# A decoder layer in three stages on one core: the borders between its stages and the opening of its attention reordered

**Profiler page.** The page is one execution under the profiler, slowest core; times in us unless marked ns, Lnnn a source line. Parts: engine busy times, 40 slices in busy tenths (PEclk is TensorE's granted clock), DMA queues, the critical chain, the costliest instruction groups (busy, mean ns, idle before and its releaser), DMA issues. The chain is left out here.

```text
span 2303.4 us, 38297 instructions
## 1 busy us (share of the span) xinstructions
PE 2174.9 (94%) x13202; PEld 1917.7 (83%) x13202; DVE 1385.9 (60%) x2533; ACT 991.9 (43%) x2080; POOL 487.3 (21%) x474
## 2 busy tenths in 40 slices
PE   5999999999999999998687979999999999999998
PEld 4888888887888887887476759999999999999997
DVE  5666665556655566666366745425666666666466
ACT  3444444445444454444362221214666566665111
POOL 1222232223222222232123400740000000000451
PEclk9999999999999999999798989999999999999999
DMA  5233232222322121111433442755888888888675
GB/s 223 98 108 100 95 108 73 73 73 74 110 73 73 58 69 55 64 46 54 126 117 111 155 151 92 288 209 162 292 275 267 283 274 276 271 280 272 222 242 197
DMA packets 194883, 356.43 MB, mean 155 GB/s; under 512 B 9857, under 2 KB 128769, under 8 KB 184961
## 3 DMA queue, kind: packets, MB, share of 16 engines
q1 hardware_dynamic: 184576, 322.01, 43.0%
q0 software_dynamic: 10240, 33.56, 4.2%
HBM read 255.92 MB, written 91.23 MB: 151 GB/s over the span
## 5 line engine op out<-in xcount | busy, mean ns | idle before, releaser
L80 PE MATMUL attn_bank<-weights_w,weights_xt 128*128 128x512 f32 x768 | 310.1, 404 | 14.3 <-DVE attn_qk L675 5.0
L81 PE MATMUL attn_bank<-weights_w,weights_xt 128*128 128x512 f32 x768 | 303.8, 396 | 0.0
L82 PE MATMUL attn_bank<-weights_w,weights_xt 128*128 128x512 f32 x768 | 303.1, 395 | 0.0
L903 POOL TENSOR_TENSOR attn_rms<-attn_sums,all_neg_half 128x4 f32<-128x4 f32 x128 | 135.8, 1061 | 746.7 <-DVE attn_sums L671 746.7
L561 ACT ACTIVATE attn_probs<-attn_bank,attn_neg_max 128x256 f32<-128x256 f32 x256 | 119.3, 471 | 300.4 <-DVE attn_neg_max L694 300.4
L80 PE MATMUL moe_gate<-moe_hT,moe_g_w 128*128 (+1 forms) x736 | 208.6, 283 | 8.2 <-DMA moe_hT<-xt_scratch 8.2
L80 PE MATMUL moe_up<-moe_hT,moe_u_w 128*128 (+1 forms) x736 | 210.1, 286 | 0.7 <-DVE moe_u_w L2384 0.7
L2191 POOL DMA_INDIRECT all_rows<-slot_out,moe_slot x64 | 68.1, 1064 | 668.2 <-DMA slot_out<-moe_y 611.0
L82 PE MATMUL moe_gate<-moe_hT,moe_g_w 128*128 (+1 forms) x736 | 208.6, 283 | 0.0
L81 PE MATMUL moe_gate<-moe_hT,moe_g_w 128*128 (+1 forms) x736 | 208.5, 283 | 0.0
L82 PE MATMUL moe_up<-moe_hT,moe_u_w 128*128 (+1 forms) x736 | 207.6, 282 | 0.0
(11 more groups left out here) (329 smaller groups left out, 5704.8 us busy)
## 6 DMA issues: line engine op xcount, KB each, us to landing
moe_d_raw<-in_w_down SPq DMA_DIRECT2D x48, 768.0 KB, 5.8
moe_g_raw<-in_w_gate SPq DMA_DIRECT2D x48, 704.0 KB, 5.8
moe_u_raw<-in_w_up SPq DMA_DIRECT2D x48, 704.0 KB, 5.6
moe_hT<-xt_scratch SPq DMA_DIRECT2D x32, 1024.0 KB, 5.9
weights_xt<-xt_scratch SPq DMA_DIRECT2D x31, 1024.0 KB, 6.4
slot_rows<-attn_zeros SPq DMA_DIRECT2D x24, 1024.0 KB, 8.6
moe_x_rows<-slot_rows SPq DMA_DIRECT2D x32, 512.0 KB, 5.8
slot_out<-moe_y SPq DMA_DIRECT2D x32, 512.0 KB, 6.5
```

What stands on the lines that cost most here:

```text
L80: nc.tensor.matmul(out, a_hi, b_lo, start=start, stop=False)
L81: nc.tensor.matmul(out, a_lo, b_hi, start=False, stop=False)
L82: return nc.tensor.matmul(out, a_hi, b_hi, start=False, stop=stop)
L903: nc.gpsimd.tensor_tensor(rms[:, n, :], sums[:, n, :], neg_half[:, 0:HG], ALU.pow).then_inc(rms_ready, 1)
```

**Old kernel.**

| what | before |
|---|---|
| median of 3 runs | 2306.51 us |
| the profiled execution, own time | 2305.17 us |
| its span | 2303.4 us |
| TensorE busy | 2174.9 us (94%) |
| VectorE busy | 1385.9 us (60%) |
| ScalarE busy | 991.9 us (43%) |
| GpSimd busy | 487.3 us (21%) |
| attention's 128x512 matmuls, mean of one | 404 ns |
| granted TensorE clock, 1060 to 1070 us (attention's rounds) | 1.00 |
| granted TensorE clock, 1100 to 1110, 1120 to 1130, 1240 to 1250 us | 0.66, 0.66, 0.69 |
| granted TensorE clock, 1370 to 1380 us (first expert step) | 0.53 |

**Task.**

```python
x = x + attn(layernorm(x))        # q,k,v = x@wq, x@wk, x@wv (16 heads of 128); rms-normed q, k
                                  # softmax(q k^T) v, then @ wo
x = x + xattn(layernorm(x), ctx)  # per head Q = x Wh, K = V = ctx Wh; scores summed over the batch,
                                  # times a decay mask; A = max(|.|, 1); O = A V
                                  # Y = norm(O)*gamma + beta; (relu(x @ wg_w) * Y) @ wo_w
x = x + ffn(layernorm(x))         # 16 experts, 4 chosen of softmax(x @ router); silu(x g) * (x u) @ d
                                  # plus sigmoid(x @ sg) * shared expert
```

**Modification.** In the opening, W_q and W_k are split in four blocks each and the first projections wait block by block; three low blocks of W_k are made on GpSimd; a projection's squares are taken as soon as it is done; W_o is split in round 0. The last attention round gets an order of its own, with the output projection cut by head and put between the heads. The contexts and the first head's weights of retention are loaded during the last attention rounds, into the place of the raw weights; out_w is loaded during the heads part; the first two tiles of the mixing part get their scale and shift on VectorE instead of GpSimd. The end of the mixing part is reordered, and the flip of the logits, their softmax exponentials and the loads of the first expert step (hT, gate weights) change places across the border to the experts.

```diff
 # attention: opening, TensorE
+                    if isinstance(j, int) and j == 0 and n == 0:
+                        pe.wait_ge(wq_first, e + 1)
+                    if isinstance(j, int) and j == 0 and n == 1:
+                        if e < EC - 1:
+                            pe.wait_ge(wk_first, e + 1)
+                        else:
+                            pe.wait_ge(wk_last, 1)
...
             def first():
                 first_flip(0)
                 first_flip(1)
+                pe.wait_ge(first_lo, 1)
+                project(0, 0)
+                project(0, 1)
                 pe.wait_ge(first_lo, 2)
-                for n in range(6):
-                    if n < 2:
-                        pe.wait_ge(w_first, n + 1)
+                project(0, 2)
+                first_flip(2)
+                first_flip(3)
+                for n in range(3, 6):
                     project(0, n)
-                    if n == 0:
-                        first_flip(2)
-                        first_flip(3)
...
 # attention: rounds, and opening on ScalarE
-            body(0, 0, 0, ln="all")
+            body(0, 0, 0, refill="o", ln="all")
...
+                first_weights(0)
                 first_high(0)
                 first_high(1)
-                for c in range(2):
-                    act.wait_ge(raw_first[c], 16)
-                    nc.scalar.activation(w[:, c, HI, :], w_raw[:, c, :], ACT.Copy).then_inc(w_first_hi, 1)
+                first_weights(1)
+                square(0, 0)
+                square(0, 1)
+                for q in range(QUARTERS):
+                    split_hi(-1, 2, q)
+                square(0, 2)
                 first_high(2)
                 first_high(3)
-                act.wait_ge(ones_ready, 1)
+                square(0, 3)
...
 # attention: opening, GpSimd
+                first_deviation(0)
+                for q in range(QUARTERS - 1):
+                    part = slice(q * HG * D, (q + 1) * HG * D)
+                    pool.wait_ge(w_first_hi, QUARTERS + q + 1)
+                    nc.gpsimd.tensor_tensor(w[:, 1, LO, part], w_raw[:, 1, part], w[:, 1, HI, part],
+                                            ALU.subtract).then_inc(wk_first, 1)
+                inverse_rms(0, 0)
+                first_deviation(1)
...
 # attention: last round, TensorE
+            def final_body(i, k):
+                score(i, 0)
+                score(i, 1)
+                flip_probs(i, 0)
+                score(i, 2)
+                weigh(i, 0)
+                flip_probs(i, 1)
+                score(i, 3)
+                output_part(i, 0)
+                weigh(i, 1)
+                turn(i, k, 0)
+                flip_probs(i, 2)
+                output_part(i, 1)
+                weigh(i, 2)
+                turn(i, k, 1)
+                flip_probs(i, 3)
+                output_part(i, 2)
+                weigh(i, 3)
+                output_part(i, 3)
...
 # rounds with ln == "second" (ScalarE; VectorE alike)
-                if ln == "second":
+                pT_high(i, 3)
+                if ln == "second" and more:
                     turned_high(k, 1)
-                pT_high(i, 3)
                 oT_high(i, 3)
+                if ln == "second" and not more:
+                    turned_high(k, 1)
...
 # SyncE, in the last rounds of attention
+            sp.wait_ge(w_ready, quarters(G - 1, 0))
+            sp.dma_start(hw_raw[:, :], head_w[0, :, :]).then_inc(contexts_early, 16)
+            for n in range(EC):
+                sp.dma_start(early_context(rows, n), ctxT[0, :, n * 512:(n + 1) * 512].rearrange(
+                    "d (c n) -> d c n", c=4)).then_inc(contexts_early, 16)
...
 # heads part: SyncE
-                load_hw(0)
-                load_ctx(0, 0)
-                load_ctx(0, 1)
                 sp.wait_ge(kept[0], kept[1])
                 load_turned(0, chunk_in[0])
-                load_ctx(0, 2)
-                load_ctx(0, 3)
...
+                sp.wait_ge(gw_ready, EC)
+                sp.dma_start(w_raw[:, :, :], out_w.rearrange("(c p) n -> p c n", p=P)).then_inc(w_loaded, 16)
...
 # mixing part: SyncE, VectorE, end on TensorE
+                sp.wait_ge(w_ready, EC)
+                for it in range(3):
+                    sp.dma_start(raw[:, :, it * P:(it + 1) * P], sh_gate[0, :, :, it * P:(it + 1) * P]).then_inc(
+                        early["gate"][it], 16)
...
+                sp.wait_ge(parts_stored, 32 * (NT // 2 - 3))
+                sp.wait_ge(gated, NT)
+                flat = wide[:, :, :, :].bitcast(F32).rearrange("p l c n -> p (l c n)")
+                sp.dma_start(flat[:, 0:2 * EC * TS], xt_dram[0, :, :, :, :].rearrange("p l c s -> p (l c s)")).then_inc(
+                    early["x"], 16)
...
+                out_w_low(0)
+                dve.wait_ge(affine_loaded, 32)
+                scaled(0, 0)
+                scaled(1, 1)
+                out_w_low(1)
+                dve.wait_ge(rstd_ready, 1)
+                shifted(0, 0)
+                gate_y(0, 0)
...
-                ln_flip(NT - 4, 0)
                 flip(NT - 1, 1)
                 out(NT - 2, 0)
+                out(NT - 1, 1)
+                ln_flip(NT - 4, 0)
                 ln_flip(NT - 3, 1)
-                out(NT - 1, 1)
...
-                route_logits(NB - 1)
-                pe.wait_ge(logit_copied, NB)
-                pe.wait_ge(added, NT)
-                for t in range(NT):
-                    last = nc.tensor.transpose(out_bank[0][:, t * W:(t + 1) * W], logitsT[:, t * P:(t + 1) * P],
-                                               ident[0:W, 0:W])
-                last.then_inc(logit_flipped, 1)
+                route_logits(NB - 1, 0, 2 * P)
+                route_logits(NB - 1, 2 * P, 4 * P)
...
 # experts: SyncE, TensorE, ScalarE
-            load_gate_part(0, g_part_loaded[0])
-            load_x(0, 0, None)
-            load_gate_part(1, g_part_loaded[1])
-            load_gate_part(2, g_loaded)
             load_w(0, 0, None, w_up, u_raw, u_loaded, u_ready)
...
+            flip_logits()
             runs(pe, step, lambda n: n == RANK_STEP)
...
+            act.wait_ge(logits_step, 3)
+            nc.scalar.activation(exp_logits[:, :, :], exp_logits[:, :, :], ACT.Exp).then_inc(exp_done, 1)
+            nc.scalar.activation(exp_gate[:, :], logits[:, :, XP], ACT.Exp, scale=-1.0).then_inc(exp_done, 1)
+            nc.scalar.preload_act_table(ACT.Silu)
             weights_high(0, 0, u_loaded, u_raw, u_w, up_done, u_hi)
```

More of the change, by code:

```diff
@@ L160, in attention @@
         out_bank = [bank[4], bank[6]]
+        end_bank = bank[0:2]
         turn_bank = [bank[7], bank[6]]
@@ L305, in keep, with load_first_x @@
                     sp.wait_ge(turned_kept, 32 * k + 32)
-            for q in range(READY):
+            def load_first_x(q):
                 tiles = slice(2 * q, 2 * q + 2)
@@ L310, in _ @@
                     x_first[q], 16)
-                if q < 2:
-                    sp.dma_start(w_raw[:, q, :], wqkv[0, q, :, :]).then_inc(raw_first[q], 16)
+            load_first_x(0)
+            for c in range(2):
+                sp.dma_start(w_raw[:, c, :], wqkv[0, c, :, :]).then_inc(raw_first[c], 16)
+            load_first_x(1)
+            load_raw(-1, 2)
             sp.dma_start(scale_in[:, 0:1], q_scale.rearrange("(p a) -> p a", a=1)).then_inc(scales_loaded, 16)
             sp.dma_start(scale_in[:, 1:2], k_scale.rearrange("(p a) -> p a", a=1)).then_inc(scales_loaded, 16)
-            load_raw(-1, 2)
+            load_first_x(2)
             load_raw(-1, 3)
@@ L454, in output, with output_part @@
                     last.then_inc(out_done, 1)
+            def output_part(i, u):
+                pe.wait_ge(oT_ready, HG * i + (u + 1))
+                if u == 0:
+                    pe.wait_ge(w_ready, quarters(G - 1, 0))
+                    pe.wait_ge(v_ready, 2 * i + 2)
+                for tile in range(2):
+                    toks = slice(tile * P, tile * P + P)
+                    cols = slice(u * E, (u + 1) * E)
+                    last = matmul3(nc, end_bank[tile][:, :], oT[:, u, HI, toks], oT[:, u, LO, toks],
+                                   w[:, 3, HI, cols], w[:, 3, LO, cols], u == 0, u == HG - 1)
+                    if u == HG - 1:
+                        last.then_inc(out_done, 1)
+            def final_body(i, k):
[17 more added lines that the diff above has]
+                output_part(i, 3)
             def body(i, b, g, more=True, refill=None, last=False, ln=None):
@@ L710, in oT_low, with add_output @@
                                         ALU.subtract).then_inc(oT_ready, 1)
-            def add_output(i, b, tile):
+            def add_output(i, b, tile, banks):
                 dve.wait_ge(out_done, 2 * i + (tile + 1))
                 rows = x[:, bass.ds(b * 2 + tile, 1), :].rearrange("p a e -> p (a e)")
-                nc.vector.tensor_tensor(rows, out_bank[tile][:, :], rows, ALU.add).then_inc(added, 1)
```

(134 more changed lines are left out.)

181 lines of the change are left out of this document (83 added, 98 removed).

**Forecast.** The prediction took TensorE to bound the kernel inside its stages and stand still at four seams; terms of 8 + 5 + 5 + 8 + 6 + 1 = 33 us off 2306.5 gave 2273 us, range 2258 to 2289.

**After the run.** New time over old: 0.9841, so faster.

The changed kernel takes 2267.66 us (median of 4 runs, 2266.67 to 2268.57) against 2306.38 us for the kernel before in the same comparison (4 runs, 2303.23 to 2306.58): 38.7 us less, a ratio of 0.9841 with a 95% interval of 0.9826 to 0.9855. The profiled execution took 2268.57 us, its span is 2266.7 us.

The account below looks back on a forecast made before the run.

Parts of the forecast that it names:

- Opening: First projections: waits for W_q's split and scaled rows mostly go, half-clock matmuls come back; 8 us.
- worst case: Opening and seams: W_o's splits delay exponentials, GpSimd's W_k halves the second projection, waits shift to transfers; 2313 us; slower, chance 0.03.
- Rounds 25 to 30: Late attention: pT halves made earlier in the last eight rounds give 1 us.
- End of attention: Last attention round: 18 of 24 output matmuls go into gaps between heads, at 0.40 us each or less; about 5 us.
- Start of retention: Retention's start: split contexts already in SBUF, 12.7 us of waits affected, queries still wait for turned rows; 5 us.
- Heads to mixing: Border into mixing: the 7.0 us wait for the first gated row goes and the clock keeps up; 8 us.
- Mixing to experts: Border into experts: waits for hT (8.2 us) and most for xn (5.2 us) go, up weights and last stores limit; 6 us.

**Why the forecast total held and several of its terms didn't.**

The forecast was 33 us off, 2273 us with a range of 2258 to 2289; measured were 2267.66 us, 38.7 us off. The main cause is the one it named: TensorE stood still at the borders between the stages, and the change lets it work there. TensorE's busy time hardly moved (2174.9 to 2172.7 us) while the span fell by 36.7 us, so the time in which it stood still fell from 128.5 to 94.0 us. Five parts have each been taken back alone, and the stretch they act on lengthened: by 6.0 us for the order at the end of the mixing part, 6.5 us for the early loads of the experts, 5.2 us for the early contexts, 4.8 us for pT (the transposed softmax weights) ahead of the turned rows (normalised rows, transposed and stored for a later round) in rounds 25 to 30, 3.5 us for outputs put into the gaps of the last round. Of these, the last doesn't show in the total (2269.11 us, 2265.45 to 2272.01). The edits of the opening weren't taken back alone. But the terms came out very unlike the forecast; that their errors nearly cancelled in the sum is luck.

- **Opening, forecast 8 us: 2.1 us one round later.** The forecast took it that the waits for the split of W_q and for scaled rows would go, and that nothing would be lost for it. The opening itself gave 9.9 us at the first score: the waits of 4.9 us for W_q and 4.5 us for scaled rows fell to 0 and 1.5 us. The step that failed was to count the move of W_o's split into round 0 as free. SyncE's next load of raw weights waits for that split, and the store of the first turned rows stands behind it in SyncE's program. It went out at 59.2 us with its data ready at 50.5 us; ScalarE waited 6.8 us for it, ahead of the next pT, and TensorE 6.6 us for that pT. The store landed 8.0 us after its issue, and under 4 us where the load isn't in front of it, so the load's traffic held it up too. Round 0 gave back 9.3 us. With that load moved behind round 4 and nothing else changed the kernel took 2261.53 us and round 0 got 7.3 us back. The forecast's worst case did say that W_o's splits might hold up the first round, but by way of its exponentials, not of a store; what the splits do besides is 2.0 us at most.
- **Rounds 25 to 30, forecast 1 us: 4.8 us.** The forecast set 1 us for pT halves made earlier in the last rounds, and this term was mis-sized. It hung on a wait for a store again: the high half of the second turned rows waits until the first has left its buffer, and before the change the last head's pT stood behind it on ScalarE in every one of these rounds. TensorE waited 0.7 to 0.9 us for pT in each, 4.9 us in all six, in the trace of the kernel before, and the forecast didn't multiply that wait by the rounds. With the turned rows put back ahead of pT in these rounds they took 202.0 us, as before, and not 197.2 us.
- **End of attention, forecast 5 us: 8.4 us.** The forecast counted only the 18 output matmuls put into gaps. They give 3.5 us: with all outputs behind the last head this stretch took 20.9 us instead of 17.4 us. The other 4.9 us were left out of the sum. In that run 2.7 us of them lie ahead of the first output matmul and 2.3 us in the outputs themselves, at a granted clock of 1.00, where the kernel before had 0.64 behind a wait of 3.5 us for the last head's pT. That wait stood in the trace, and the forecast passed over it. That it went because turned rows no longer stand ahead of pT in the last round is argued from ScalarE's order; it wasn't tried alone.
- **Start of retention, forecast 5 us: 8.5 us.** The forecast let less than half of the 12.7 us of waits for contexts go, as the queries still wait for turned rows. The early contexts gave 5.2 us: loaded at the start of the stage, the waits of 8.5 and 3.4 us came back, and this stretch took 28.4 us instead of 23.2 us. The rest, 3.3 us, is open: the other edits of the start weren't tried alone, and the stretch scatters between 22.1 and 24.8 us in kernels that share them.
- **Heads to mixing, forecast 8 us: 3.8 us.** The step that the wait of 7.0 us for the first gated row goes and the clock stays up failed in its second half. That wait fell to 0.5 us, but the first output then waits 2.3 us for out_w's third and fourth low blocks, and the clock is at 0.66 in the 5 us after it. These blocks (the low halves of out_w's split) took 2.84 us for two (VectorE's timeline below) while GpSimd worked on y, the rows it scales and shifts; the first two took 0.69 us each.
- **Mixing to experts, forecast 6 us: 13.0 us.** The forecast took the waits for hT (8.2 us) and most of those for xn (5.2 us) to go, bounded by the up weights' landing and the last stores. It was counted too low by half: 6.2 us came ahead of the first routing matmul, and with the old order of the last flips and outputs put back that stretch took 86.6 us instead of 80.5 us; 6.9 us came behind it, and with hT and the gate weights loaded at the experts' start 6.5 of them went. The bound named, the stores that must land, was real: the experts' first matmul still waited 3.3 us for the stage to end, and the last stores landed 0.5 us ahead of it.

In the experts 2.5 us were given back (39.2 to 36.7 us), where the expert steps themselves are unchanged. Of the last 12 matmuls of the kernel, nine ran at half clock in this execution (0.66 granted from 2257 to 2262 us) and all at full clock in that of before: some 1.5 us; the rest, 1 us, accrues over the steps. The heads part took 1.3 us longer than before in this profile and 0.1 to 0.9 us less than before in all six variants, so that loss looks like scatter of one execution. What sets these small shifts wasn't tried.

VectorE's timeline after, the four low halves of out_w and the two operations beside the last pair; then GpSimd's, which is at y during the last two; then the stretch of the new wait and the one behind it (busy us of each engine, granted clock, DMA share, GB/s):

```profile
1207.56 0.69 DVE L1818 TENSOR_TENSOR mix_ow<-all_raw,mix_ow 128x512 fp32r<-128x512 f32 x1
...
1211.16 0.69 DVE L1818 TENSOR_TENSOR mix_ow<-all_raw,mix_ow 128x512 fp32r<-128x512 f32 x1
...
1215.98 0.68 DVE L1834 TENSOR_TENSOR mix_wyT<-mix_flip,mix_wyT 128x512 fp32r<-128x512 f32 x1
1216.59 2.84 DVE L1818 TENSOR_TENSOR mix_ow<-all_raw,mix_ow 128x512 fp32r<-128x512 f32 x2
1219.35 0.68 DVE L1829 SCALAR_TENSOR_TENSOR all_wy<-mix_gate,all_y 128x512 f32<-128x512 f32 x1
```

```profile
1215.86 1.35 POOL L1942 TENSOR_TENSOR all_y<-all_y,mix_beta_b 128x512 f32<-128x512 f32 x1
1217.17 1.71 POOL L1940 TENSOR_TENSOR all_y<-all_y,mix_gamma_b 128x512 f32<-128x512 f32 x1
1218.96 1.63 POOL L1942 TENSOR_TENSOR all_y<-all_y,mix_beta_b 128x512 f32<-128x512 f32 x1
```

```profile
1215.00:1220.00 5.00, 2.73 (x14) 2.09 (x13) 4.96 (x6) 0.60 (x1) 4.84 (x4) 1.00 0.54 169
1220.00:1225.00 5.00, 5.00 (x16) 3.92 (x16) 2.12 (x4) 0.00 (x0) 3.16 (x3) 0.66 0.01 2
```

**What to carry to other kernels.**

Before work is moved, list what waits for its end on every engine, the engine that issues the transfers included: a load that waits for the moved work holds up the transfers behind it in the same queue, first by its wait and then by its traffic, here 7.3 us for one load. Then read the gain off the starts of the same instructions in both traces, seam by seam; a total that comes out right can hide a term that was given back. A wait of under 1 us that comes back in every round is worth as much as a long one at a border: here 0.8 us in each of six rounds, 4.8 us.

**What the runs showed of the hardware.**

SyncE issued in the order of its program here: a semaphore wait ahead of one load delayed an unrelated store whose data were ready by 8.7 us (50.5 to 59.2 us). The Trainium skill, page "Perfetto Trace Analysis", section "Per-engine timelines", draws this: the semaphore wait of an HWDGE transfer (the kind that SyncE issues) is spent in the issuing sequencer, which is free for the next instruction only after that. The trace agrees. The store then took 8.0 us to land beside 1.5 MB of loads issued just ahead of it, and under 4 us in the kernel before and with the 1 MB load moved away.

Two VectorE subtractions of 128x512 with both inputs in SBUF (the on-chip memory) took 2.84 us beside GpSimd's multiplications and additions of the same size, where each took 0.69 us beside GpSimd's powers of a few columns. In the kernel before the same four took 1.42 and 1.74 us beside GpSimd's work on y and 0.68 us each once it had ended. VectorE operations of that size right around the slow pair, each with one input in PSUM (the memory that matmuls write), took 0.68 us beside the same GpSimd work. The Trainium skill, page "SBUF — State Buffer", section "Who interferes with whom", says that a VectorE instruction with two SBUF inputs contends with a GpSimd instruction that reads SBUF, and one with at most one SBUF input (outside the modes that use both ports) does not; the port pair that they share is "an exclusive lock". The trace agrees in kind: VectorE lost about as much as one GpSimd instruction lasts (2.84 less twice 0.69 is 1.5 us, and those last 1.35 to 1.71 us).

TensorE's clock fell behind these waits and cost more there: after the 2.3 us wait for out_w it was granted 0.66 over 5 us, that is the lower of its two levels (1.2 and 2.4 GHz) for most of the stretch; after the 6.6 us wait in round 0, 0.62 from 70 to 75 us, where with the raw weight load moved behind round 4 it had 1.00 from 62 to 75 us; after the 3.3 us wait at the experts' start, 0.50 from 1335 to 1340 us.
